# A four-layer graph network: padding groups of the first layer left out, batch norm statistics and affine moved, first table stored among the weights

**Trace summary.** How to read it: one execution, slowest core, us unless ns; L and a number is a source line. 1 busy time by engine, 2 the same in 40 slices (tenths; PEclk the granted TensorE clock), 3 DMA queues, 4 the chain that set the end, 5 groups by cost and what they waited for, 6 DMA issues and landing times.

```text
span 8323.8 us, 172504 instructions
## 1 busy us (share of the span) xinstructions
PE 6117.9 (73%) x30516; PEld 5020.8 (60%) x30516; DVE 3869.4 (46%) x16230; ACT 1759.6 (21%) x5996; POOL 6146.1 (74%) x6457
## 2 busy tenths in 40 slices
PE   6777777777666666666656666666668999999999
PEld 4666666666555555555544444444447888888887
DVE  7777777777633333333333333333333444444444
ACT  5333333333200000000001110111002222222222
POOL 6777777777377777777767777777776777777776
PEclk7555555555555555555555555555555555555555
DMA  4222222222222222222222222222222232322322
GB/s 116 68 68 68 68 68 68 67 68 67 80 63 64 63 64 63 63 64 63 63 61 70 70 70 70 70 70 70 70 70 72 79 80 79 79 79 79 80 79 70
DMA packets 547599, 592.31 MB, mean 71 GB/s; under 512 B 251539, under 2 KB 428681, under 8 KB 546922
## 3 DMA queue, kind: packets, MB, share of 16 engines
q0 software_dynamic: 206336, 422.99, 19.5%
q1 hardware_dynamic: 243626, 117.11, 5.8%
q10 hardware_dynamic: 96960, 46.41, 2.2%
HBM read 524.46 MB, written 61.32 MB: 70 GB/s over the span
## 4 chain that ended last, share of the span: by engine, by line
POOL 38%; PE 28%; issue 19%; DVE 7%; DMA 3%; DVEq 2%; ACT 1%; SPq 1%; POOLq 1%; ACTq 0%
POOL ring L957 38%; PE bank L1362 28%; DMA ring<-h_table,idx 2%; DVEq L292 1%; DVE U L522 1%; SPq L970 1%; DVE U L521 1%; DMA U<-u_table 0%; DVE U L547 0%; POOLq L274 0%; DVE U L545 0%; DVEq L349 0%; ACT U L1226 0%; DVE U L640 0%; ACT R L1173 0%
## 5 line engine op out<-in xcount | busy, mean ns | idle before, releaser
L957 POOL DMA_INDIRECT ring<-h_table,idx x4836 | 4611.1, 953 | 1633.8 <-issue 1593.5
L1362 PE MATMUL bank<-S,ring 128*128 128x32 f32 x12920 | 3081.8, 403 | 540.3 <-DMA ring<-h_table,idx 414.9
L1362 PEld LDWEIGHTS bank<-S,ring 128*128 128x128 f32 x12920 | 2875.8, 328 | 869.5 <-issue 809.5
L957 POOL DMA_INDIRECT ring<-a_table,idx x1612 | 1533.9, 952 | 514.3 <-issue 509.4
L1282 ACT ACTIVATE U<-U,eps_c 64x1 f32<-64x1 f32 x606 | 178.4, 294 | 3580.3 <-DVE U L787 3559.0
L1362 PE MATMUL bank<-S,CD 64*128 64x128 f32 x3224 | 835.1, 438 | 10.6 <-DMA S<-b_table 10.0
L1362 PE MATMUL bank<-S,ones 128*1 128x32 f32 x3224 | 235.8, 237 | 735.3 <-DMA ring<-h_table,idx 638.0
L1362 PEld LDWEIGHTS bank<-S,CD 64*128 64x128 f32 x3224 | 717.2, 325 | 90.1 <-issue 77.4
L1226 ACT ACTIVATE U<-U 128x139 f32<-128x139 f32 x1624 | 496.2, 307 | 831.1 <-DVE U L522 819.4
L1362 PEld LDWEIGHTS bank<-S,ones 128*1 128x1 f32 x3224 | 174.0, 101 | 778.3 <-issue 778.1
L483 DVE TENSOR_TENSOR S<-iota,dloc 128x128 f32<-128x128 f32 (+1 forms) x1615 | 469.5, 291 | 349.3 <-issue 334.0
(11 more groups left out here) (216 smaller groups left out, 6584.6 us busy)
## 6 DMA issues: line engine op xcount, KB each, us to landing
ring<-h_table,idx POOLq DMA_INDIRECT x4836
CD<-in_ea_rows SPq DMA_DIRECT2D x403, 64.0 KB
ring<-a_table,idx POOLq DMA_INDIRECT x1612
U<-u_table SPq DMA_DIRECT2D x1218, 8.7 KB
xh_table<-U ACTq DMA_DIRECT2D x202, 64.0 KB
U<-xh_table SPq DMA_DIRECT2D x202, 64.0 KB
U<-in_ea_cols SPq DMA_DIRECT2D x58, 154.0 KB
ea_rows<-in_ea_cols SPq DMA_DIRECT2D x58, 154.0 KB
```

Source lines behind the costliest of these rows:

```text
L957: g.indirect_dma_start(out=ring[:, c, j, :], out_offset=None, in_=tables[l][:, :], in_offset=bass.IndirectOffsetOnAxis(ap=idx[:, p, k:k + ...
L1362: return nc.tensor.matmul(to, l_, r_, start=start, stop=stop)
```

**Starting point.**

| what | before |
|---|---|
| time, median of 3 runs | 8327.11 us (8325.26 to 8328.5) |
| the profiled execution's own time / its span | 8325.92 us / 8323.8 us |
| busy: PE, DVE, ACT, POOL | 73%, 46%, 21%, 74% |
| POOL: 6448 indirect gathers | 6145.0 us, about 0.95 us each |
| granted TensorE clock, mean | 0.506 of full speed |
| chain that ended last | POOL 38%, PE 28%, issue 19%, DVE 7% |

**Task.**

```python
def _L0_gnn_ref(x, edge_index, edge_attr, Wq, bq, Wk, bk, Wv, bv, We, Wskip, bskip, gamma, beta):
    q, k, v = x @ Wq.T + bq, x @ Wk.T + bk, x @ Wv.T + bv      # 6250 nodes, 128 features
    e = edge_attr @ We.T                                       # 206250 edges, sorted by dst
    q, k, v = q[dst], k[src] + e, v[src] + e
    alpha = (q * k).sum(-1) * scale
    ex = jnp.exp(alpha - segment_max(alpha, dst)[dst])
    w = ex / segment_sum(ex, dst)[dst]
    h = relu(segment_sum(v * w[:, None], dst) + x @ Wskip.T + bskip)
    return gamma * (h - h.mean(0)) * lax.rsqrt(h.var(0) + 1e-5) + beta     # statistics over the nodes
...
h = jnp.maximum(_layernorm(x, axis=-1), 0.0);  x = x + _L0_gnn_ref(h, edge_index, edge_attr_10, ...)
h = jnp.maximum(_layernorm(x, axis=-1), 0.0);  x = x + _L1_gnn_ref(h, ...)   # mean of h[src] by dst, two weights
h = jnp.maximum(_layernorm(x, axis=-1), 0.0);  x = x + _L2_gnn_ref(h, ...)   # weighted sum of h[src], one weight
h = jnp.maximum(_layernorm(x, axis=-1), 0.0);  x = x + _L3_gnn_ref(h, ...)   # edge network, sum by dst, update
```

**Modification.** Five parts. (1) In the first layer nothing is done for groups 403 to 405. (2) The last span covers 128 nodes, not 224. (3) Of the 13 batch norm statistics 11 are taken inside the last turn (its second superstep, one or two after each group), 2 after the last span. (4) The batch norm affine runs on GpSimd (13 chunks) before its gathers of the next layer, not on ScalarE. (5) At the start the weight loads are put in another order and split in 13 parts, with one store of the first table after each part.

```diff
--- before.py
+++ after.py
@@ -44,6 +44,11 @@
 FN0_ANY = -(-N // FW0)
 TILES = -(-N // P)
 LAG = PIECE + 3
+
+
+SHORT = 32 * (NBR - PIECE * (NS - 1))
+DONE = (N - 32 * (NBR - PIECE * (NS - 2))) // 512
+assert SHORT <= FW0
 CHUNKS = [(k, min(TILES, k + TB)) for k in range(0, TILES, TB)]
 NC = len(CHUNKS)
 XLOADS = ((0, 1), (1, 2), (2, 4), (4, 8), (8, NC - 1), (NC - 1, NC))
@@ -362,7 +367,7 @@
         def group(i, c, lag):
 
             j, e = before(i, c, lag)
-            return (j, e) if not isinstance(j, int) or 0 <= j * BODY + e < NB else None
+            return (j, e) if not isinstance(j, int) or 0 <= j * BODY + e < NBR else None
 
         def superstep(i, q, lag):
 
@@ -631,22 +636,34 @@
 
                     at = bass.ds(span_base(eng, j, base), FW0)
                     if FEW_:
-                        eng.wait_ge(added[0], after(NW * PIECE * (j + 1)))
+                        eng.wait_ge(added[0], after(NW * min(PIECE * (j + 1), NBR) if isinstance(j, int) else NW * PIECE * (j + 1)))
                     v.tensor_scalar(fa0, A[:, at], 1.0, None, ALU.mult)
                     v.tensor_scalar(fd0[0:EP, :], C[0:EP, at], 1.0, None, ALU.mult).then_inc(fin0["st"], 1)
 
+                def new_nodes(j):
+
+                    return SHORT if FEW_ and isinstance(j, int) and j == NS - 1 else FW0
+
+                def stats0(some):
+
+                    for k in some:
+                        last = v.bn_stats(bst[:, k, :], OT[:, k * 512:min((k + 1) * 512, N)])
+                    return last
+
                 def divide0(j, b_):
                     eng.wait_ge(fin0["y"], j + 1)
-                    link(v.reciprocal(frc0, b_[:, FW0:2 * FW0]))
-                    link(v.tensor_tensor(fy0, b_[:, 0:FW0], frc0, ALU.mult))
+                    n = new_nodes(j)
+                    link(v.reciprocal(frc0[:, FW0 - n:], b_[:, 2 * FW0 - n:2 * FW0]))
+                    link(v.tensor_tensor(fy0[:, FW0 - n:], b_[:, FW0 - n:FW0], frc0[:, FW0 - n:], ALU.mult))
 
                 def finish0(j, base=None):
 
-                    at = bass.ds(span_base(eng, j, base), FW0)
+                    n = new_nodes(j)
+                    at = bass.ds(span_base(eng, j, base), FW0) if n == FW0 else slice(N - n, N)
                     if isinstance(j, int) and j == 0:
                         eng.wait_ge(node["skip"], NC)
-                    link(v.tensor_tensor(fy0, fy0, R[:, at], ALU.add))
-                    v.tensor_scalar(OT[:, at], fy0, 0.0, None, ALU.max).then_inc(fin0["o"], 1)
+                    link(v.tensor_tensor(fy0[:, FW0 - n:], fy0[:, FW0 - n:], R[:, at], ALU.add))
+                    v.tensor_scalar(OT[:, at], fy0[:, FW0 - n:], 0.0, None, ALU.max).then_inc(fin0["o"], 1)
 
                 def early(k):
 
@@ -683,7 +700,7 @@
                         if soft and k == 1:
                             scan_ends(weighed)
                         marked = mark(*next_) if next_ else None
-                        if new:
+                        if new and group(i, c, -2):
                             locate(i * BODY + c + 2, c)
                         if soft and k == 2:
                             eng.wait_ge(ex_ready, after(weighed + 1))
@@ -709,14 +726,19 @@
                             split((q - 1) % 2, 4, PIECE)
                         if spans and k == 6:
                             finish0(closed)
-                        if new and k == 6:
+                        if k == 6 and superstep(i, q, 0) is not None:
                             distances(2 * i + q, i, q)
+                        if FEW_ and isinstance(i, int) and i == IT - 1 and q == 2:
+                            some = range(k * DONE // PIECE, (k + 1) * DONE // PIECE)
+                            if k == 0:
+                                eng.wait_ge(fin0["o"], NS - 2)
+                            stats0(some)
 
                 locate(0, 0)
                 locate(1, 1)
                 supersteps(eng, layer0, t, 2 * (1 + 10 + PIECE + 7 + (3 if FEW_ else 0)))
 
-                eng.wait_ge(added[0], after(NW * NB))
+                eng.wait_ge(added[0], after(NW * NBR))
 
                 def span(j, base):
                     stage0(j, base)
@@ -726,9 +748,7 @@
                     all_spans(span)
                 eng.wait_ge(fin0["o"], FN0)
 
-                for k, o in enumerate(range(0, N, 512)):
-                    last = v.bn_stats(bst[:, k, :], OT[:, o:min(o + 512, N)])
-                link(last)
+                link(stats0(range(DONE if FEW_ else 0, -(-N // 512))))
                 v.bn_aggr(bmv, bst).then_inc(bn["var"], 1)
                 eng.wait_ge(bn["sd"], 1)
                 link(v.reciprocal(bsc, bsd))
@@ -941,6 +961,11 @@
             g.affine_select(out=ident[:, :], in_=ident[:, :], compare_op=ALU.not_equal, fill=1.0, base=0, pattern=[[-1, P]],
                             channel_multiplier=1).then_inc(consts, 1)
             for l in range(LAYERS):
+                if l == 1:
+
+                    eng.wait_ge(bn["ready"], 1)
+                    for c in range(NC):
+                        g.tensor_scalar(OT[:, nodes(c)], OT[:, nodes(c)], bsc, bsh, ALU.mult, ALU.add).then_inc(bn["y"], 1)
                 if l < 2:
                     eng.wait_ge(h_stored, 16 * (l + 1) * NC)
                 else:
@@ -978,30 +1003,28 @@
                     load(wide(to)[0:height(c1 - 1), t0:t1, :], by_chunk(d["x"], t0, t1), x_in[k])
 
             one = lambda a: a.rearrange("(a n) -> a n", a=1)
+            column = lambda n: d[n].rearrange("(n a) -> n a", a=1)
             load_x(R)
             load(dst_i, d["dst_cols"][:, 1:NT + 1], dst_in)
             load(last_i, d["dst_cols"][P - 1:P, 1:NT + 1], dst_in)
             for p in range(2):
                 load(idx[:, p, :], d["src_cols"][:, p * ST:(p + 1) * ST], idx_ready[p])
-            for n in raw:
-                load(raw[n], d[{"q": "L0_gnn_Wq", "v": "L0_gnn_Wv", "skip": "L0_gnn_Wskip", "w2": "L3_gnn_W2", "wu": "L3_gnn_Wu"}[n]])
-            load(raw_w1, d["L3_gnn_W1"])
-            for to, n in ((WKb[:, 0:F], "L0_gnn_Wk"), (WN[:, :], "L1_gnn_W_neigh"), (WS[:, :], "L1_gnn_W_self"), (W2L[:, :], "L2_gnn_W")):
-                load(to, d[n])
+            weights = [(WKb[:, 0:F], d["L0_gnn_Wk"]), (raw["q"], d["L0_gnn_Wq"]), (raw["skip"], d["L0_gnn_Wskip"]), (WKb[:, F + 1:], d["L0_gnn_We"]),
+                       (WKb[:, F:F + 1], column("L0_gnn_bk")), (bq_c[:, :], column("L0_gnn_bq")), (raw["v"], d["L0_gnn_Wv"]),
+                       (raw["w2"], d["L3_gnn_W2"]), (raw["wu"], d["L3_gnn_Wu"]), (raw_w1, d["L3_gnn_W1"])]
+            for k in range(3):
+                weights += [(bv_we[:, k, 1:], d["L0_gnn_We"]), (bv_we[:, k, 0:1], column("L0_gnn_bv"))]
+            weights += [(to[:, :], column(n)) for to, n in ((b2_c, "L3_gnn_b2"), (g0_c, "L0_gnn_gamma"), (be0_c, "L0_gnn_beta"), (bskip_c, "L0_gnn_bskip"))]
+            weights += [(WN[:, :], d["L1_gnn_W_neigh"]), (WS[:, :], d["L1_gnn_W_self"]), (W2L[:, :], d["L2_gnn_W"])]
+            weights += [(to[:, :], d[n].partition_broadcast(P)) for to, n in ((bself, "L1_gnn_b_self"), (g3, "L3_gnn_gamma"), (be3, "L3_gnn_beta"), (b1, "L3_gnn_b1"))]
+            weights += [(to, one(d[n])) for to, n in ((btwo[:, :], "L2_gnn_b"), (c_bu[1:2, :], "L3_gnn_bu"))]
             with nc.allow_non_contiguous_dma(reason="small weights beside a bias column"):
-                load(WKb[:, F + 1:], d["L0_gnn_We"])
-                for k in range(3):
-                    load(bv_we[:, k, 1:], d["L0_gnn_We"])
-                    load(bv_we[:, k, 0:1], d["L0_gnn_bv"].rearrange("(n a) -> n a", a=1))
-                load(WKb[:, F:F + 1], d["L0_gnn_bk"].rearrange("(n a) -> n a", a=1))
-                load(bq_c[:, :], d["L0_gnn_bq"].rearrange("(n a) -> n a", a=1))
-                load(b2_c[:, :], d["L3_gnn_b2"].rearrange("(n a) -> n a", a=1))
-                for to, n in ((g0_c, "L0_gnn_gamma"), (be0_c, "L0_gnn_beta"), (bskip_c, "L0_gnn_bskip")):
-                    load(to[:, :], d[n].rearrange("(n a) -> n a", a=1))
-            for to, n in ((bself, "L1_gnn_b_self"), (g3, "L3_gnn_gamma"), (be3, "L3_gnn_beta"), (b1, "L3_gnn_b1")):
-                load(to[:, :], d[n].partition_broadcast(P))
-            for to, n in ((btwo[:, :], "L2_gnn_b"), (c_bu[1:2, :], "L3_gnn_bu")):
-                load(to, one(d[n]))
+                for c, (t0, t1) in enumerate(CHUNKS):
+                    for to, of in weights[c * len(weights) // NC:(c + 1) * len(weights) // NC]:
+                        load(to, of)
+
+                    eng.wait_ge(ln[0]["h"], c + 1)
+                    load(by_chunk(h_table, t0, t1), wide(A)[0:height(c), t0:t1, :], h_stored)
 
             def load_idx(l, i, p):
 
@@ -1015,9 +1038,6 @@
                 eng.wait_ge(done, after(n - 1))
                 load(to[:, c % 2, :], d[name][:, bass.ds(n * TB * P, TB * P)], ea_in[c % 2])
 
-            for c, (t0, t1) in enumerate(CHUNKS):
-                eng.wait_ge(ln[0]["h"], c + 1)
```

(32 more changed lines are left out.)

**Estimate beforehand.** GpSimd's stream of indirect gathers, one about every 1.25 us, was taken to bound the kernel. 18.5 us off the gap minus 5 at the start gave about 13.5 us faster: 8313 us, with 8301 to 8326 holding 8 times in 10.

**Effect.** The edit hardly moved the run time (-0.19%).

| | before | after |
|---|---|---|
| time, median | 8327.52 us (15 runs, 8325.26 to 8330.91) | 8312.85 us (15 runs, 8309.62 to 8315.6) |
| ratio | | 0.9981, 95% interval 0.9974 to 0.9989 |
| the profiled execution: time / span | 8325.92 / 8323.8 us | 8315.6 / 8313.8 us |
| busy PE, DVE, ACT, POOL | 73%, 46%, 21%, 74% | 73%, 46%, 21%, 74% |
| last gather of the first layer / first of the next (start) | 2086.02 / 2191.05 us | 2092.82 / 2182.56 us |

The kernel is 14.7 us faster, 0.18%.

A forecast was written before the change was run, and what follows sets the result against it.

The forecast's parts named there:

- the sign: Whole kernel: faster by over 0.2% had chance 0.39, within 0.2% 0.57, slower by over 0.2% 0.04.
- The pause was forecast at 18.5 us less: GpSimd's gap between the first layer's last gather and the next layer's first, 104.09 us long, shrinks by 18.5 us.
- The last softmax starts about 5 us earlier without the padding groups' products: First layer's end: padding groups' products begin at 2094.71; without them the last softmax starts about 5 us earlier.
- Three sums less bring the last span 6.5 us forward, eleven early statistics cost 3 us: First layer's end: dropping three TensorE sums of 1.92 us each stages the last span 6.5 us earlier; early statistics cost 3.
- The shorter span gives 2 us: Last span of the first layer: being shorter, it may give 2 us.
- Eleven statistics leave the end, 6.5 us: Behind the last span: of 7.39 us of batch norm statistics two pieces stay, which removes 6.5 us.
- The affine off ScalarE gives 1.5 us: Before the next layer's gathers: VectorE takes about 2.2 us a chunk against 2.43, worth about 1.5 us.
- The start was forecast at 5 us: Kernel start: a late TensorE stalls GpSimd at the gather reusing the first buffer, plus 5 us.
- the 6 us of twelve stores at 0.5 us: Kernel start: twelve table stores ahead of the last weights delay TensorE 6 us; at 0.8 us each almost 10.
- the slack of 1 us at that gather: Kernel start: the gather reusing the first buffer, at 122.27, follows the first sum, begun at 119.42, by about 1 us.
- The later layers are untouched: Layers after the first: the time moves only by the gap and by whatever delays the first layer's gathers.
- The slow case of the forecast: Start costs 9 us, early statistics hide nothing, GpSimd affine at 5 us a chunk adds over 30: near 8348 us.

**Why the predicted time came out, and which steps missed.**

The forecast was 13.5 us faster, 8313 us; measured were 14.7 us (8327.52 to 8312.85 us). The time and the sign were right and so was the outline, a shorter pause between two layers against a later start. Several terms of the sum were off, and an effect that the forecast did not have, 6 to 7 us in the last layer, filled the difference: that the time came within 1.2 us was luck.

**The main cause.** GpSimd's gathers pace the first three layers, and the pause in them between the first two layers went from 105.03 to 89.74 us. That is 15.3 us, all of it in code that the change touches. The start took 6 to 7 us of it back, and the last layer gave 6 to 7 us that have nothing to do with less work.

**The pause was forecast at 18.5 us less and gave 15.3.**
- *The last softmax starts about 5 us earlier without the padding groups' products.* This is the term that missed most: 1.1 us. VectorE and TensorE in that stretch were held by the previous span's three matmuls and its division (a reciprocal of 1.55 us), which stay, and the padding products lay beside them. With the padding groups put back in the changed kernel this stretch was 20.09 us against 18.98.
- *Three sums less bring the last span 6.5 us forward, eleven early statistics cost 3 us*, net 3.5: measured 3.9. Each term was a little too large. The sums were worth 5.8 us, and the early statistics cost 1.9 us (with all statistics put last the stretch was 24.66 us against 26.56).
- *The shorter span gives 2 us*: 3.0. From the staging to the reciprocal it took 2.55 us instead of 3.79; the reciprocal fell from 1.56 to 0.96 us, and two idle stretches of VectorE behind it, 0.86 and 0.15 us, were gone.
- *Eleven statistics leave the end, 6.5 us*: 6.5, from 7.42 to 0.90 us.
- *The affine off ScalarE gives 1.5 us*: 0.8. ScalarE had worked three chunks ahead, so before the change VectorE was already at its own pace of 2.19 us a chunk for the first half, and only the later chunks ran at 2.43.

**The start was forecast at 5 us, and cost 6 to 7.** The mechanism was as forecast: TensorE waits for all 29 weights, the last was issued at 33.28 us behind twelve table stores, TensorE began at 36.31 us instead of 28.10, and the gather that reuses the first buffer stood for 9.49 us. With the old start the changed kernel took 8306.66 us, 6.2 less. With the new start and TensorE waiting for its first six weights alone it took 8305.78 us, 7.1 less, so it is the wait and not the stores. The size was too small for two reasons. TensorE was delayed by 8.2 us, not by the 6 us of twelve stores at 0.5 us: the stores took 0.43 to 0.52 us each, but the loads between them also took longer than before. And the slack of 1 us at that gather was read from one execution; in the changed kernel with the old start it waited 1.85 us for TensorE's sum, and in the kernel before with 68 added instructions 3.18 us. With the old start the first sum begins at 119.42, 123.39 and 122.11 us in three kernels, with the new one at 125.69, 130.18, 128.89 and 128.55 in four: 6.7 us apart on average, with a scatter of 4 us within each. The trace before was an early one.

**The last layer was not in the forecast: 6 to 7 us.** "The later layers are untouched" was true of the code and not of the time. TensorE is busy 99% of the last layer, so a wait of a few tenths of a us in each of the loop's 27 turns shows: a turn took 70.55 us before and 70.32 after. The change shortened VectorE's list ahead of that loop from 3761 entries to 3701, and short delays of VectorE that no semaphore explains moved to instructions that TensorE does not wait for. One semaphore increment more in the changed kernel (entry 3702) made it 5.8 us slower and the last layer 2053.8 us instead of 2047.3; 68 increments in the kernel before (entry 3829, 128 behind 3701) made it 6.8 us faster and the last layer 2048.2 us. A turn took 70.32 to 70.35 us in the four kernels whose loop begins at 3701 or 3829, and 70.54 to 70.60 us in the four where it begins at 3702, 3754 or 3761. So the place in the list is shown to be the cause. That the delays come from the fetch of instructions is argued only. The Trainium skill, page "Runtime: NRT & Kernel Launch", section "Instruction fetch mechanics", says that instructions are streamed in blocks of 256 and that a block's crossing is mostly hidden; no run here shows a fetch by itself, and here a delay of 0.2 to 0.5 us a turn is visible. Blocks of 256 alone would also put the delays of a loop that begins at 3829 elsewhere than those of one that begins at 3701, and they stand at the same instructions of the turn.

**The sum as measured:** 15.3 less in the pause, 6.2 more at the start, 6.4 less in the last layer. One small term more: the pause of GpSimd between the second and third layers is 17.59 and 17.62 us in the two kernels with the old first layer and 19.36 to 19.68 us in the six with the changed one, 1.9 us more. It was there with the start, the statistics and the padding groups each put back; whether it comes from the affine, from the short span or from the place of the code wasn't tried. Together 13.6 us, against 14.7 measured; the rest is within the few us by which the other stages differ between executions.

**The slow case of the forecast**, near 8348 us, was added up wrongly. A start of 9 us, early statistics that gain nothing and 30 us for an affine at 5 us a chunk that gains nothing either make about 8352 us. It did not come near: GpSimd took 0.77 us a chunk of the affine.

**What to carry to other kernels.**

Before a load is moved, look up who waits for the whole batch: one counter over 29 loads made a later load of a weight that is needed much later delay the first matmul, and a second counter took the cost away. Work that is removed beside something longer gives back only what stuck out, so read the engines' next steps in that very stretch; statistics that move into a stretch paced by another engine were worth 4.6 of their 6.5 us. Where a loop runs with one engine at 99%, a difference of some 0.1% may come from where the code lies: test it with one added instruction before it is credited to an edit.

**What the runs showed of the hardware.**

- One semaphore increment on VectorE, between two layers, changed the time by 5.8 us through a loop of 27 turns that starts over 850 entries later in its list; 68 of them, in another kernel, made it 6.8 us faster.
- GpSimd's affine over 128x512 fp32, scalars by partition, took 9.43 us for 13 chunks, 0.77 us for a full one and 0.44 us for the last, 106 wide. Beside it a small VectorE instruction was long, 0.79 us where the same took 0.16:

```profile
2151.56 0.79 DVE L412 SCALAR_TENSOR_TENSOR U<-U 128x4 f32<-128x4 f32 x1
...
2163.18 0.16 DVE L412 SCALAR_TENSOR_TENSOR U<-U 128x4 f32<-128x4 f32 x1
```

The Trainium skill, "GPSIMD Engine Reference", section "1. Specifications", has GpSimd and VectorE share SBUF interfaces, with contention where a VectorE instruction has two SBUF inputs, as this one has; the traces agree: in all six kernels with the affine on GpSimd the first of these took 0.78 to 0.80 us and the second, still beside it, 0.23 us, and in the kernel before, with the affine on ScalarE, the first took 0.17 us.
- One gather took 6.99 us instead of 0.94. It began just before VectorE's clearing of A over 128 partitions and ended 1.2 us behind it, and the same is in all eight traces, 6.7 to 7.8 us, 7.76 before. A clearing of the same length over 33 partitions, from 100.44 us on, left the gathers beside it at 0.94 us; but so did one over 128 partitions ahead of the third layer, so the cause stays open:

```profile
89.70 6.99 POOL L982 DMA_INDIRECT ring<-h_table,idx  x1 [0.30 <-issue]
...
90.08 5.39 DVE L681 MEMSET A<- 128x6400 f32 x1 [1.28 <-issue]
...
4215.66 5.39 DVE L904 MEMSET A<- 128x6400 f32 x1 [1.28 <-issue]
...
4219.26 0.94 POOL L982 DMA_INDIRECT ring<-h_table,idx  x1 [19.45 <-issue]
```
